# Propagation with edges laid out column by column, run sums on TensorE, and state streamed from device memory

### Which function is being tuned?

```python
row = jnp.concatenate([edge_index[0], loop]); col = jnp.concatenate([edge_index[1], loop])
w = jnp.concatenate([edge_weight, jnp.ones((num_nodes,))])
deg = segment_sum(w, row); dinv = rsqrt(maximum(deg, 1e-12)); w = dinv[row] * w * dinv[col]
def step(carry, _):
    h, acc = carry
    h = segment_sum(w[:, None] * h[col], row)
    return (h, acc + h), None
(_, acc), _ = lax.scan(step, (x, zeros_like(x)), None, length=10)
h = 0.1 * x + 0.9 * acc / 10
h = relu(h @ W0 + b0) @ W1 + b1
```

### What was edited?

The sorted edges are laid out column by column: edge e lies in column e // 128, partition e % 128, so a run of equal source nodes runs down a column. For every column a 128 x 128 matrix is built once, held in SBUF, and holds the weights times the node's scale wherever two edges share a source. A step's chunk is then 14 matmuls, one `scalar_tensor_tensor` per column for the node's own state, one addition into the total, and a copy by ScalarE. The old state and the total are no longer held in SBUF but loaded and stored chunk by chunk. Runs that cross columns are closed at the end of each step from the first and last rows, which two small DMAs per chunk collect. GpSimd's index copies are gone and its loops are unrolled. The perceptron beside the steps has its PSUM buffers single instead of double; `slot_pass` goes by 10 blocks of 20 columns instead of 14 of 14. Two more `recycle` calls (a reset of DMA and semaphores) are made.

```diff
...
+def load_columns(sp, pr, records, landed):
+    sp.dma_start(pr.rec[:, :, :], records.rearrange("(t p) w -> p t w", p=P)[:, :, 0:3]).then_inc(landed, 16)
...
+            pool.wait_ge(located, 1)
+            set_limit()
+            for t in range(T):
+                pool.indirect_dma_start(place_of, bass.IndirectOffsetOnAxis(ap=last_row[:, t:t + 1], axis=0),
+                                        rows[:, t:t + 1], None, bounds_check=limit, oob_is_err=False).then_inc(sent, 16)
+            pool.wait_ge(sent, 16 * T)
+        @block.sync
+        def _(sp):
+            sp.wait_ge(key_made, 2)
+            sp.dma_start(after[0:P - 1, :], key[1:P, :]).then_inc(shifted, 16)
+            sp.dma_start(after[P - 1:P, 0:T - 1], key[0:1, 1:T]).then_inc(shifted, 16)
+            sp.wait_ge(shifted, 32)
+            nodes.sync(sp, x2, ys)
...
+def carry_over(pe, pr, to, tails):
+    pe.matmul(to[0:HB, 0, :], pr.before[:, 0:HB], tails[:, 0, :], start=True, stop=True)
+    pe.matmul(to[0:HB, 1, :], pr.before[:, HB:T], tails[:, 0, :], start=True, stop=False)
+    return pe.matmul(to[0:HB, 1, :], pr.before_b[:, :], tails[:, 1, :], start=False, stop=True)
...
+            pool.wait_ge(ready, 1)
+            for t in range(T):
+                pool.indirect_dma_start(pr.place[:, t:t + 1], None, place_of,
+                                        bass.IndirectOffsetOnAxis(ap=other[:, t:t + 1], axis=0),
+                                        bounds_check=None, oob_is_err=True).then_inc(landed, 16)
+            pool.wait_ge(landed, 16 * T)
...
+            for n in range(T // Q):
+                wait_for(pe, made, n - 1)
+                for q in range(Q):
+                    t = n * Q + q
+                    last = pe.matmul(ps_k[n % 2][:, q * P:(q + 1) * P], key[:, t:t + 1].to_broadcast([P, P]),
+                                     k.ident[:, :], start=True, stop=True)
+                last.then_inc(spread_out, 1)
+                if n > 0:
+                    degrees(n - 1)
+            degrees(T // Q - 1)
...
+            for t in range(T):
+                act.activation(sums[:, t, :], sums[:, t, :], ACT.Copy, scale=scale[:, t:t + 1]).then_inc(scaled, 1)
...
+                    last = dve.tensor_scalar(sums[:, t, :], ps_k[n % 2][:, q * P:(q + 1) * P], key[:, t:t + 1],
+                                             w_all[:, t:t + 1], ALU.is_equal, ALU.mult)
...
+                sp.wait_ge(landed[s], (c // 2 + 1) * 16 * CH)
+                sp.wait_ge(k.opened, 1)
+                sp.dma_start(x2_cells[:, cols_of(c), :], gb[s][:, :, :]).then_inc(freed[s], 16)
+                sp.dma_start(x2_cells[to, T + half, :], gb[s][0:1, :, :].rearrange("p t f -> p (t f)")
+                             ).then_inc(freed[s], 16)
+                sp.wait_ge(g_made, c + 1)
+                sp.dma_start(cells[:, cols_of(c), :], g[s][:, :, :]).then_inc(sent[s], 16)
+                sp.dma_start(heads[to, half, :], g[s][0:1, :, :].rearrange("p t f -> p (t f)")).then_inc(sent[s], 16)
+                sp.wait_ge(tot_made, c + 1)
+                sp.dma_start(total_cells[:, cols_of(c), :], tot[s][:, :, :]).then_inc(sent[s], 16)
+            sp.wait_ge(over_made, 1)
+            sp.dma_start(cells[0:HB, T:T + 2, :], pr.over_g[:, :, :]).then_inc(over_sent, 16)
+            sp.wait_ge(over_sent, 16)
...
-            ch4 = Chain(dve, over_chain)
-            over = spread(o.over[:, :].rearrange("p (t o) -> p t o", o=1), P, T, D)
-            ch4.link(dve.tensor_tensor(pr.total[:, :, :], pr.g[:, :, :], over, ALU.mult))
-            ch4.link(dve.tensor_reduce(pr.over_g[:, :], pr.total[:, :, :].rearrange("p t f -> p f t"), AX.X, ALU.add))
-            ch4.link(dve.tensor_scalar(pr.total[:, :, :], pr.g[:, :, :], 0.1 / 0.09 - 1.0, None, ALU.mult))
-            ch4.link(dve.tensor_scalar(pr.over_total[:, :], pr.over_g[:, :], 0.1 / 0.09 - 1.0, None, ALU.mult))
...
-            limits = bound_register(pool, k, N + SLOTS + P - 1)
-            def step(n, table):
-                gather_rows(pool, k, table, None, [pr.other], gb, idx, staged, landed, freed, 1,
-                            turn0=n * NIT, limits=limits,
-                            ready=((stored, (n + 1) * 16 * PARTS), (over_stored, (n + 1) * 16)))
-            step(0, tables[0])
-            step(1, tables[1])
+            limit, set_limit = bound_register(pool, k, TABLE - 1)
+            def step(n, q):
+                for c in range(NCH):
+                    s = c % 2
+                    if c >= 2 or later(n):
+                        pool.wait_ge(cols_made, n * NCH + (c - 1))
+                    if c == 0 and later(n):
+                        for side in range(2):
+                            pool.wait_ge(stored[side], n * NIT * 16)
+                        pool.wait_ge(over_stored, n * 16)
+                    pool.wait_ge(k.opened, 1)
+                    set_limit()
+                    for t in range(CH):
+                        at = c * CH + t
+                        pool.indirect_dma_start(gb[s][:, t, :], None, tables[q],
+                                                bass.IndirectOffsetOnAxis(ap=pr.place[:, at:at + 1], axis=0),
+                                                bounds_check=None if t else limit, oob_is_err=t > 0).then_inc(landed[s], 16)
+            step(0, 0)
+            step(1, 1)
...
+            def load_old(q, c):
+                sp.dma_start(old[c % 2][:, :, :], cells[q][:, cols_of(c), :]).then_inc(old_landed[c % 2], 16)
+            def load_total(c):
+                sp.dma_start(tot[c % 2][:, :, :], total_cells[:, cols_of(c), :]).then_inc(tot_landed[c % 2], 16)
+            def step(n, q, last=False):
+                for c in range(NCH):
+                    s = c % 2
+                    if c + 1 < NCH or not last:
+                        before = n * NIT + (c + 1) // 2
+                        if not isinstance(before, int) or before > 0:
+                            sp.wait_ge(tot_stored[1 - s], before * 16)
+                        load_total((c + 1) % NCH)
+                    sp.wait_ge(new_made, n * NCH + (c + 1))
+                    sp.dma_start(cells[1 - q][:, cols_of(c), :], new[s][:, :, :]).then_inc(stored[s], 16)
+                    to, half = head_rows(c)
+                    for tile, p in ((heads, 0), (tails, P - 1)):
+                        sp.dma_start(tile[to, half, :], new[s][p:p + 1, :, :].rearrange("p t f -> p (t f)")
+                                     ).then_inc(edged[s], 16)
+                    sp.dma_start(total_cells[:, cols_of(c), :], tot[s][:, :, :]).then_inc(tot_stored[s], 16)
+                    if c + 2 < NCH:
+                        load_old(q, c + 2)
+                    elif not last:
+                        sp.wait_ge(stored[s], (n * NIT + (NIT - 1)) * 16)
+                        load_old(1 - q, c + 2 - NCH)
...
                 sp.wait_ge(over_made, n + 1)
-                sp.dma_start(tables[to][N + SLOTS:N + SLOTS + P, :], pr.over_g[:, :]).then_inc(over_stored, 16)
-            def step(n, q):
-                last = isinstance(n, int) and n == steps - 1
-                if not last:
-                    store_slots(n, 1 - q, range(0, 6))
-                if not isinstance(n, int) or n > 0:
-                    store(2 * n - 1, 1, 2 * n, n)
-                    load(2 * n + 1, 1)
-                if not last:
-                    store_slots(n, 1 - q, range(6, 11))
+                sp.dma_start(cells[1 - q][0:HB, T:T + 2, :], pr.over_g[:, :, :]).then_inc(over_stored, 16)
                 store(2 * n, 0, 2 * n + 1, n + 1)
                 if not last:
                     load(2 * n + 2, 0)
-                    store_slots(n, 1 - q, range(11, NCH))
-                    store_over(n, 1 - q)
-            for c in range(NCH):
-                sp.dma_start(slot_rows(slot_tables[0], c), flat(pr.g[:, slot_cols(c), :])).then_inc(stored, 16)
-            sp.dma_start(tables[0][N + SLOTS:N + SLOTS + P, :], pr.over_g[:, :]).then_inc(over_stored, 16)
+                    for side in range(2):
+                        sp.wait_ge(stored[side], (n + 1) * NIT * 16)
...
             def turn(step):
+                for c in range(NCH):
+                    s = c % 2
+                    at = step * NCH + c
+                    pe.wait_ge(landed[s], (step * NIT + (c // 2 + 1)) * 16 * CH)
+                    wait_for(pe, new_made, at - 1)
+                    for t in range(CH):
+                        last = pe.matmul(ps[s][:, t * D:(t + 1) * D], sums[:, c * CH + t, :], gb[s][:, t, :],
+                                         start=True, stop=True)
+                    last.then_inc(cols_made, 1)
+                    if c in UNITS:
+                        side, g = UNITS[c]
+                        if g == 0:
+                            pe.wait_ge(loaded[side], (step + 1) * 32)
+                        mlp.tensor_group(pe, 2 * step + side, side, g)
                 for s in range(2):
```

(137 more changed lines are left out.)

743 lines of the change are left out of this document (446 added, 297 removed).

### Where does the old version spend its time?

How to read it: one execution, slowest core, us unless ns; L and a number is a source line. 1 busy time by engine, 2 the same in 40 slices (tenths; PEclk the granted TensorE clock), 3 DMA queues, 4 the chain that set the end, 5 groups by cost and what they waited for, 6 DMA issues and landing times. The chain is left out here.

```text
span 9518.7 us, 54389 instructions
## 1 busy us (share of the span) xinstructions
PE 3017.3 (32%) x12762; PEld 1954.1 (21%) x12762; DVE 4773.1 (50%) x6757; ACT 923.1 (10%) x1605; POOL 6576.1 (69%) x5915
## 2 busy tenths in 40 slices
PE   4432301220177630000122112121211256693792
PEld 2221100220033210000111111111111145451551
DVE  5543302568366753025454455445555544594693
ACT  0000001220022211000000000000000012110210
POOL 0777776757577747775777777777777735687786
PEclk9876755665555655555555555555555555896996
DMA  0002001100211013012121121212112121523624
GB/s 6 5 12 65 6 6 25 23 16 14 77 22 22 20 48 118 0 44 70 50 61 52 50 60 52 57 53 61 50 49 58 37 91 40 134 19 25 180 17 67
DMA packets 452943, 443.61 MB, mean 47 GB/s; under 512 B 315411, under 2 KB 359501, under 8 KB 449040
## 3 DMA queue, kind: packets, MB, share of 16 engines
q0 software_dynamic: 219872, 149.29, 9.7%
q1 hardware_dynamic: 232948, 292.89, 9.2%
HBM read 241.24 MB, written 244.48 MB: 51 GB/s over the span
## 5 line engine op out<-in xcount | busy, mean ns | idle before, releaser
L227 POOL DMA_INDIRECT prop_steps_rows<-table,prop_steps_idx x1960 | 2382.4, 1216 | 699.6 <-issue 587.9
L2175 DVE TENSOR_TENSOR prop_steps_buf<-prop_steps_rows,by_src_weight 128x896 f32<-128x896 f32 x140 | 235.1, 1679 | 1393.0 <-DMA prop_steps_rows<-table,prop_steps_idx 1392.6
L1702 PE MATMUL prop_steps_ps_o<-prop_steps_w,prop_steps_hidden 128*128 128x64 f32 x1600 | 362.1, 420 | 1338.9 <-DVE prop_steps_both L1776 1338.8
L2498 POOL DMA_INDIRECT base<-conv_rows_rows_all,spline_to x392 | 657.0, 1676 | 135.2 <-issue 126.2
L1702 PEld LDWEIGHTS prop_steps_ps_o<-prop_steps_w,prop_steps_hidden 128*128 128x128 f32 x1600 | 345.5, 328 | 1405.5 <-issue 1123.2
L193 POOL DMA_INDIRECT rec_src<-sort_rec_stage,sort_rec_idx x392 | 473.0, 1207 | 136.7 <-issue 114.8
L193 POOL DMA_INDIRECT rec_dst<-sort_rec_stage,sort_rec_idx x392 | 427.7, 1091 | 136.5 <-issue 114.7
L227 POOL DMA_INDIRECT att_rows_rows<-in_x_dram,att_rows_idx x392 | 429.7, 1096 | 132.1 <-issue 120.7
L1481 POOL DMA_INDIRECT pair_rows_rows<-x,pair_rows_idx x392 | 415.0, 1059 | 126.5 <-issue 115.2
L2564 PE MATMUL conv_rows_ps_m<-conv_rows_w,conv_rows_zt 128*128 128x320 f32 x1568 | 475.3, 447 | 47.6 <-DVE conv_rows_prod L2706 45.5
L1677 PE MATMUL prop_steps_ps_t<-all_ident,prop_steps_ht 128*128 128x128 f32 x200 | 63.5, 422 | 1060.9 <-DMA prop_steps_b<-in_L_gnn_b_dram 627.1
(11 more groups left out here) (456 smaller groups left out, 8718.6 us busy)
## 6 DMA issues: line engine op xcount, KB each, us to landing
table<-prop_g SPq DMA_DIRECT2D x140, 448.0 KB, 2.5
prop_steps_rows<-table,prop_steps_idx POOLq DMA_INDIRECT x1960, 2.6
table<-slots_yt SPq DMA_DIRECT2D x32, 781.2 KB
xh<-prop_steps_both SPq DMA_DIRECT2D x20, 1250.0 KB
base<-conv_rows_yt SPq DMA_DIRECT2D x130, 192.0 KB, 3.7
base<-slot_pass_zeros SPq DMA_DIRECT2D x2, 6304.0 KB, 28.0
x<-in_x_dram SPq DMA_DIRECT2D x1, 12500.0 KB, 42.1
x<-x SPq DMA_DIRECT2D x1, 12500.0 KB
```

The source lines that it names most:

```text
L227: pool.indirect_dma_start(stages[s][:, t, g, :], None, table, bass.IndirectOffsetOnAxis(ap=idx_stage[s][:, g, t:t + 1], axis=0), bounds_ch ...
L1702: last = pe.matmul(self.ps_o[:, q * D:(q + 1) * D], self.hidden[:, ring, h, q % 2, q // 2 * P:(q // 2 + 1) * P], self.w1[:, h, :], start=h ...
L2175: dve.tensor_tensor(buf[:, :, :], gb[s][:, :, 0, :].rearrange("p t f -> p f t"), weight.to_broadcast([P, D, CH]), ALU.mult).then_inc(freed ...
L2498: pool.indirect_dma_start(base, bass.IndirectOffsetOnAxis(ap=spline.to[:, t:t + 1], axis=0), rows_all[:, t, :], None, bounds_check=None, o ...
```

### How fast was the old version?

| | |
|---|---|
| median of 3 runs | 9517.54 us (9506.1 to 9522.62) |
| the profiled execution's own time | 9520.43 us |
| its span | 9518.7 us |
| POOL (GpSimd) busy | 6576.1 us, 69% |
| DVE (VectorE) busy | 4773.1 us, 50% |
| PE (TensorE) busy | 3017.3 us, 32% |
| scatter of places (`slots`), with normalization of all nodes beside it | 223.8 us busy and 69.9 us idle on POOL, 196 issues |
| gather of places (`find`) | 3794.7 to 4050.2 us, 196 issues |
| gathers of the steps | 4391.7 to 7638.8 us, 1,960 issues |
| scatter of `slot_pass` | 200.2 us busy and 201.1 us idle on POOL, 196 issues |

### What happened to the run time?

The kernel now needs 4.6% less time.

The changed kernel takes 9073.44 us (median of 4 runs, 9041.97 to 9095.57) against 9511.82 us for the kernel before on the same chip (4 runs, 9496.57 to 9522.62). The ratio is 0.9539 with a 95% interval of 0.9516 to 0.9561: 438 us less, faster. The profiled execution of the changed kernel is the fastest of its four, with a span of 9040.3 us, so the two traces differ by 478.4 us (9518.7 - 9040.3).

The account below looks back on a forecast made before the run. The prediction took GpSimd's 196 successive gathers per step to bound the kernel where the change acts. Its terms summed to 470 + 45 + 10 + 20 - 35 = 510 us less, giving 9,010 us, range 8,880 to 9,200.

Parts of the forecast that it names:

- Shorter gathers: Propagation steps: 196 gathers fall from 1.216 to 0.945 us, nearly all of 53 us per step back, less about 5 us.
- The 5 us per step set aside for the perceptron's normalization: Propagation steps: about 5 us of the gathers' 53 us per step not regained, since the perceptron's normalization stays.
- The premise that an operation reading PSUM leaves a gather alone: Gathers in the steps: beside an addition with a PSUM operand a gather stays at 0.94 us.
- Index copies: Propagation steps: GpSimd's index copies, about 1 us in each of 14 chunks, go.
- The end of a step: After a step's gathers: edge rows by DMA, three matmuls, over rows and another store take 23 us where about 13 stood.
- One step: Each of ten propagation steps: 196 x 1.25 + 5 + 23 + some 5 for waits = 278 us, 47 less.
- TensorE's work per chunk: Matmuls of a step's chunk: 14/16 of 3.68 us, far under a chunk's 17.5 us.
- The start of propagation and the gather of places: Before the steps: start of propagation 45 us less without its large end operations; gather of places 10 less without index copies.
- The scatter of places: Before the gather of places: the scatter starts later behind small operations, 20 us more.
- `slot_pass`: Stage after the propagation steps: loses perhaps 20 us.
- the 15 us set aside for two resets: Whole kernel: two added resets cost 15 us more.
- The rival that would have made it slower: Steps about 330 us, kernel 9,560 us, if PSUM operations delay gathers and a step's end takes 40 us; slower: chance 0.05.

### Why was the prediction right, and which of its terms were off?

**Main cause.** The kernel got 438 us faster because the ten propagation steps' 1,960 gathers, which GpSimd issues one after another and which set the steps' pace, are no longer lengthened by VectorE: the mean gather fell from 1,216 to 971 ns, 480 us in all. Before, VectorE ran products, a scan and additions with both operands in SBUF beside them; the new work takes its sums from PSUM. With six unused additions of two SBUF operands put into 12 of 14 chunks of every step the mean gather rose to 1,051 ns and the kernel took 9265.7 us; with the same additions reading one operand from PSUM it stayed at 971 ns (9123.1 us); with copies of the removed operations put into the same chunks it was 1,152 ns and 9418.0 us. The traces also show what decides: in the kernel before, 606 of the 1,960 gathers took over 1.15 us, and every one of them had begun while a VectorE operation with two SBUF operands ran. Those held by the five removed operations ended 0.75 to 0.83 us after the operation. The 107 that began before such an operation did, with VectorE idle, took at most 1.04 us. The Trainium skill, page "SBUF — State Buffer", section "Who interferes with whom", says that a VectorE instruction with two SBUF inputs contends with a GpSimd one that reads SBUF, and one with at most one SBUF input (outside the two-port modes) does not. The traces agree: 1.81 us beside two SBUF tiles, 0.94 beside PSUM and beside a reduction. The same section infers that `tensor_tensor` does not hold up the making of descriptors; here the gathers, which read their indices from SBUF, were held by just that operation, to 1.81 us, and the measurement decides for them. Whether the reading of the indices or the making of the descriptors waits, no run here separates.

**Shorter gathers (48 us per step expected).** Right: 479.8 us over ten steps. Of the old per-chunk delay the removed operations explained 86% when they were put back; the rest is that the gathers then began later in the operations that held them. The 5 us per step set aside for the perceptron's normalization are there too: 55 gathers of the changed kernel are still held by it, 45 us in all. The premise that an operation reading PSUM leaves a gather alone rested on one row, and there the operation began 0.39 us after the gather. An operation with two SBUF operands that began so late hardly lengthened one either (1.03 us), so that row could not tell the two apart; that the premise holds was luck as far as that row goes, and the run with additions reading PSUM shows it.

**Index copies (about 1 us in each of 14 chunks).** The copies and their waits, 141.4 us over ten steps, went. But in the kernel before, with only the copies taken out, the time fell by 94 us (ratio 0.9901), since each chunk's first gather then waits 0.30 us like all others. The prediction's sum for a step has that wait in every one of the 196 gathers, at 1.25 us each, and was not hurt.

**The end of a step (23 us for about 13).** The new end was right, 205.2 / 9 = 22.8 us; the old one was 137.0 / 9 = 15.2 us, so the loss was 68 us over nine steps and not 90.

**One step (278 us, 47 less than before).** A step took 281.7 us, 45.6 less than the 327.3 before. Gathers and the issue ahead of them took 253 us per step ((1902.6 + 629.5) / 10) where 250 were reckoned, and waits for the matmuls 7 where 5 were. From first to last gather the ten steps gave 441 us where 470 were expected; the longest single wait, 11.6 us, fell in the first step, where TensorE stood until the perceptron's weights had landed.

**TensorE's work per chunk (14/16 of 3.68 us, so 3.2 us).** Wrong by a factor of two. The row of before counted 16 records for 8 matmuls, as a float32 matmul leaves two; a chunk's 14 matmuls are 28 records and take 6.23 us. Busy for 149 of 281 us TensorE still bounds nothing, but the last chunk's matmuls lie in the end of the step.

**The start of propagation and the gather of places (45 + 10 us less).** Close: 63.8 us less from the first gather of places to the first gather of the steps. Of these, 50 us lie between the last gather of the first state and the first gather of the steps (70.5 us before, 20.4 after).

**The scatter of places (20 us more).** This step failed: the time from first scatter to first gather of places grew by 93.0 us. The prediction looked at when the scatter starts, but it neither started nor ended late: first scatter at 3474.0 us (3481.5 before), last at 3750.5 (3778.9). What grew is the normalization of all nodes beside it, from 18.2 to 24.0 us per block, at 85 GB/s instead of 129; GpSimd then stood idle for 127.7 us. The new layout puts 128 neighbouring sorted edges into one scatter, whose four-byte writes then go to neighbouring places. With the writes sent 1,560 bytes apart the block took 18.4 us, the gather of places started 90.7 us earlier, and the kernel took 8971.2 us.

**`slot_pass` (perhaps 20 us less).** Under-sized: 65.9 us less from first to last scatter, less 9.8 us more ahead of it. Ten blocks at 31.2 us (starts of the normalization from 7311.6 to 7592.6 us) replaced fourteen at 27.1 us (7722.7 to 8074.6 us). This time goes with the granted clock: in five traces with the new `slot_pass` these scatters took 302.6 us at a granted clock of 0.61, 311 at 0.58 (two traces) and 328 at 0.55 and 0.56, and with the old one 368.5 us at 0.54 and 360.3 at 0.57. At like clocks the new form so gains some 40 to 50 us (an estimate from these pairs). Which part of it the larger blocks bring was not tried.

The misses nearly cancel, so that the total came closer than its terms: that is luck. Of the 510 us forecast, the steps gave 29 less and the scatter of places cost 73 more; `slot_pass` gave 36 more, the start 9 more, the stretches before and behind 10 more, and the 15 us set aside for two resets are already in the stretches as measured: 510 - 29 - 73 + 36 + 9 + 10 + 15 = 478 us, the difference of the traces. The medians differ by 438. In four traces of kernels with this same scatter the next gather started at 3872.8 to 3900.0 us, and `slot_pass` varies by 26 us with the clock, as said, with the traced execution at its fast end. These two stages can so make up most of the 54 us between the runs of the changed kernel, and of the 31 us by which its median lies above its traced execution; that they do is not shown, as no slower execution of it was traced.

**The rival that would have made it slower** (VectorE's PSUM operations hold gathers too, and the end of a step takes 40 us, so steps of 330 us) is ruled out by the run with additions reading PSUM, 971 ns, and by the end of a step, 22.8 us.

### What carries over to other kernels?

Where GpSimd's indirect DMAs set the pace, look at what VectorE runs beside them: an operation with an operand in PSUM, or a reduction with one input, left a gather at 0.94 us, while one with two SBUF inputs that ran as the gather began stretched it to 1.8 us beside a short one and 2.1 us beside a scan, though VectorE was busy for only half of a step. Long operations cost most, since the gather waits for what is left of them. When a layout is transposed, check the addresses that each indirect DMA writes and what DMA work runs beside it, even where the number of writes stays. And price a float32 matmul by two records of the profile.

### What did the runs show that was not expected?

- Four-byte scatters to neighbouring rows took the bulk DMA beside them from 129 to 85 GB/s, although they moved only 0.1 MB; spread by 1,560 bytes they cost nothing visible (128 GB/s).
- That bulk DMA, over 125 partitions, kept a DMA share of 0.33 and no more in all three kernels, about 5 of 16 engines. The Trainium skill, page "DMA: Bandwidth & Descriptors", section "Why a DMA increments its semaphore by 16 and not by 1", says that a transfer uses the largest number of engines up to 16 that divides its slowest dimension, which is 5 for 125. The share fits that; no run here changed the 125.
- A gather is held by the operation that runs when it begins, until about 0.8 us after that operation's end, and not by those that follow: in six back-to-back additions with two SBUF operands, gathers took 1.81, 0.94, 1.82 and 1.01 us.
- TensorE was busy for 149 of 281 us of a step, where it had been for 62 of 325, and its granted clock stayed at 0.50, the level of 1.2 GHz.
